# Moving row scaling, stores and shared units in a one-core attention and mixture-of-experts kernel

**Profile.** The page is one execution under the profiler, slowest core; times in us unless marked ns, Lnnn a source line. Parts: engine busy times, 40 slices in busy tenths (PEclk is TensorE's granted clock), DMA queues, the critical chain, the costliest instruction groups (busy, mean ns, idle before and its releaser), DMA issues.

```text
span 1684.4 us, 18561 instructions
## 1 busy us (share of the span) xinstructions
PE 1474.3 (88%) x7000; PEld 1037.0 (62%) x7000; DVE 671.4 (40%) x1328; ACT 367.3 (22%) x657; POOL 349.3 (21%) x382
## 2 busy tenths in 40 slices
PE   5849999977999999999879788988799999999990
PEld 4527888866888888888666566666444444444430
DVE  3336665544433232142447666675311111111114
ACT  3323222213431222212323222221111111111010
POOL 1001111111224214234213212121112222222210
PEclk9979999996999999989989888898799999999995
DMA  7956344344322001011104102236469999999958
GB/s 229 363 204 165 94 108 124 82 122 135 95 68 75 7 25 51 0 39 66 38 28 163 69 32 69 82 113 231 169 244 384 400 401 398 395 400 400 396 171 305
DMA packets 121298, 292.17 MB, mean 173 GB/s; under 512 B 19200, under 2 KB 36608, under 8 KB 121216
## 3 DMA queue, kind: packets, MB, share of 16 engines
q1 hardware_dynamic: 100976, 248.83, 41.5%
q0 software_dynamic: 7168, 16.78, 4.1%
q10 hardware_dynamic: 13072, 25.43, 4.0%
HBM read 240.41 MB, written 50.59 MB: 173 GB/s over the span
## 4 chain that ended last, share of the span: by engine, by line
PE 59%; DVE 9%; DMA 4%; POOL 2%; issue 2%; ACT 2%; SPq 0%; DVEq 0%; POOLq 0%; ACTq 0%
PE sc L1399 10%; PE acc L1420 5%; PE acc L1377 5%; PE tb L102 5%; PE tb L103 4%; PE tb L104 4%; PE acc L102 4%; PE acc L103 4%; PE acc L104 4%; PE acc L1373 2%; PE sc L102 2%; PE sc L104 2%; PE sc L103 2%; DMA o_parts<-sums_d 1%; PE tb L1388 1%
## 5 line engine op out<-in xcount | busy, mean ns | idle before, releaser
L1100 POOL TENSOR_TENSOR f_h_lo<-f_h,f_h_hi 128x512 fp32r<-128x512 f32 x64 | 82.6, 1290 | 297.1 <-ACT f_h_hi L1522 297.1
L1829 DVE TENSOR_TENSOR e_h<-e_sg,sc 128x384 f32<-128x384 f32 x32 | 17.7, 554 | 255.3 <-PE sc L1399 255.3
L102 PE MATMUL tb<-f_xt_hi,up_hi 128*128 128x512 f32 x256 | 106.1, 414 | 4.8 <-DVE a_kbd L1772 2.5
L1420 PE MATMUL acc<-e_wd,e_ht 128*64 128x512 f32 x384 | 89.5, 601 | 23.1 <-DVE e_ht L1832 23.1
L103 PE MATMUL tb<-f_xt_hi,up_lo 128*128 128x512 f32 x256 | 104.2, 407 | 0.0
L104 PE MATMUL tb<-f_xt_lo,up_hi 128*128 128x512 f32 x256 | 104.0, 406 | 0.0
L102 PE MATMUL acc<-dn_hi,f_h_hi 128*128 128x512 f32 x256 | 100.0, 391 | 0.0
L104 PE MATMUL acc<-dn_lo,f_h_hi 128*128 128x512 f32 x256 | 99.7, 389 | 0.0
L103 PE MATMUL acc<-dn_hi,f_h_lo 128*128 128x512 f32 x256 | 99.6, 389 | 0.0
L1741 DVE TENSOR_TENSOR f_h<-f_relu 128x512 f32<-128x512 f32 x64 | 44.1, 689 | 130.8 <-ACT f_relu L1518 121.4
L97 POOL TENSOR_TENSOR e_carriers<-ident 1x1 f32<-1x1 f32 x64 | 23.8, 371 | 326.4 <-ACT e_y L1589 321.3
(11 more groups left out here) (243 smaller groups left out, 3361.6 us busy)
## 6 DMA issues: line engine op xcount, KB each, us to landing
e_wg<-in_L_ffn_w_gate SPq DMA_DIRECT2D x64, 768.0 KB, 11.1
e_wu<-in_L_ffn_w_up SPq DMA_DIRECT2D x64, 768.0 KB, 14.3
e_wd<-in_L_ffn_w_down SPq DMA_DIRECT2D x64, 768.0 KB, 14.2
v_hi_d<-f_v2hi ACTq DMA_DIRECT2D x16, 512.0 KB, 4.6
v_lo_d<-f_v2lo ACTq DMA_DIRECT2D x16, 512.0 KB, 6.0
a_v_hi<-v_hi_d SPq DMA_DIRECT2D x16, 512.0 KB, 6.6
a_v_lo<-v_lo_d SPq DMA_DIRECT2D x16, 512.0 KB, 10.0
o_parts<-sums_d SPq DMA_DIRECT2D x16, 512.0 KB, 7.6
```

The lines of the kernel that those rows point to most:

```text
L102: pe.matmul(out, l_hi, r_hi, start=first, stop=False)
L1100: pool.tensor_tensor(h_lo[:, c % 2, :], h_f[:, :], h_hi[:, c % 2, :].bitcast(F32), ALU.subtract)\
L1420: mm = pe.matmul(yb[c, :], ht[:, t, c], wd[(2 * q + j) % NSLOT][:, t, :], start=(t == 0), stop=(t == IT - 1))
```

**Timings so far.**

| | before |
|---|---|
| median of 3 | 1687.11 us (1683.26 to 1689.84) |
| the profiled execution, its own time | 1686.39 us |
| its span, first to last instruction | 1684.4 us |
| TensorE busy | 1474.3 us, 88% |
| VectorE busy | 671.4 us, 40% |
| ScalarE busy | 367.3 us, 22% |
| GpSimd busy | 349.3 us, 21% |
| mean granted TensorE clock | 0.933 |

**Reference program.**

```
# x: 4 sequences x 512 tokens x 512; ctx: 4 x 64 x 128; each _ref adds to the residual stream
x = x + _L0_xattn_ref(_layernorm(x), ctx_512, ...)
x = x + _L0_ffn_ref(_layernorm(x), ...)      # 512 -> 2048 -> 512, relu squared, plus x @ expert_weight, then layer norm
x = x + _L1_xattn_ref(_layernorm(x), ctx_512, ...)   # 16 heads of 32, 64 keys per sequence
x = x + _L1_ffn_ref(_layernorm(x), ...)
return x

# _L1_ffn_ref: 64 experts, top 4 of 64 per token, 64 slots per expert, and a shared expert
logits = xf @ w_router.T
top_vals, top_idx = jax.lax.top_k(logits, K)
w_tok = jax.nn.softmax(top_vals, axis=-1)
...
x_ec = xf[tok_ec]
g = jax.nn.silu(jnp.einsum('ech,ehi->eci', x_ec, w_gate))
u = jnp.einsum('ech,ehi->eci', x_ec, w_up)
y = jnp.einsum('eci,eih->ech', g * u, w_down)
combined = jnp.zeros_like(xf).at[tok_ec.reshape(-1)].add((y * w_ec[..., None]).reshape(-1, h))
sg = jax.nn.silu(xf @ w_sh_gate)
su = xf @ w_sh_up
combined = combined + sg * su @ w_sh_down
```

**Change tried.** Rows are scaled (r_scale) one step later than their statistics; their stores, and those of the residual sums, are issued by ScalarE ahead of its copy of the turned rows, no longer by SyncE. In the dense stage the closing layer norm of a block moves into the next block, and its affine part comes one place ahead of the final addition. In the second attention the scaling and turning of the next block's rows is spread over more steps. The shared expert's up and down weights are loaded earlier and lie elsewhere, as do two of its work tiles. In the pairs the next pair's tokens are turned after the hidden values; the first three pairs get no shared unit, and pairs 5, 10, 15, 20 and 25 get two.

```diff
-EXPERT_AT = {6: 0, 8: 1, 10: 2, 12: 3}
+EXPERT_AT = {7: 0, 9: 1, 11: 2, 13: 3}
...
+            if b > 0 and c == 0:
+                out += [("y_stats", b - 1, st) for st in range(ST)]
+            if b > 0 and c == 1:
+                out += [("y_scale", b - 1, st) for st in range(ST)]
             if b > 0 and 1 <= c < 1 + ST:
-                out.append(("f_fin", b - 1, c - 1))
+                out.append(("f_aff", b - 1, c - 1))
+            if b > 0 and 2 <= c < 2 + ST:
+                out.append(("f_fin", b - 1, c - 2))
...
-            out += [(kind, b, st) for kind in ("f_sum", "y_stats", "y_scale") for st in range(ST)]
+            out += [("f_sum", b, st) for st in range(ST)]
...
+        n = g - ST - 2
+        if n >= 0 and n % M < ST:
+            out.append(("r_scale", n // M, n % M))
...
+        for b in range(1, NB):
+            out += [("x", b, k) for k, lag in enumerate((-1, 0, 1, 2)) if g == (b - 1) * M + lag]
...
-            out += [("a_stats", b, g - first + 5)] if b >= 1 and 0 <= g - first + 5 < ST else []
-            out += [("a_scale", b, st) for st in range(ST)] if b >= 1 and g == first - 1 else []
-            out += [("x", b, k) for k, lag in enumerate((-1, 0, 1, 1)) if b >= 1 and g == first + lag]
+            if b >= 2:
+                out += [("a_stats", b, st) for st, lag in enumerate((-6, -5, -5, -4)) if g == first + lag]
+                out += [("a_scale", b, st) for st, lag in enumerate((-3, -3, -2, -2)) if g == first + lag]
+            elif b == 1:
+                out += [("a_scale", b, st) for st, lag in enumerate((-4, -3, -2, -2)) if g == first + lag]
...
-        for lag, kinds in ((4, ("rt",)), (3, ("r_exp", "rc")), (2, ("rl",)), (1, ("rx",)), (0, ("r_stats", "r_scale"))):
+        for lag, kinds in ((4, ("rt",)), (3, ("r_exp", "rc", "r_w")), (2, ("rl",)), (1, ("rx",)), (0, ("r_stats",))):
...
-    plan += [("res", LAST, M - 1), ("r_stats", LAST, 3), ("r_scale", LAST, 3), ("rx", LAST, 2), ("rl", LAST, 0),
-             ("unit", 0), ("rx", LAST, 3), ("r_exp", LAST, 0), ("rc", LAST, 0), ("rl", LAST, 1), ("unit", 1),
-             ("rt", LAST, 0), ("r_exp", LAST, 1), ("rc", LAST, 1), ("unit", 2), ("rt", LAST, 1), ("slots",)]
-    plan += [("unit", n) for n in range(3, 6)] + [("xg", 0)]
+    plan += [("r_scale", LAST, 2), ("res", LAST, M - 1), ("r_stats", LAST, 3), ("rx", LAST, 2), ("unit", 0),
+             ("r_scale", LAST, 3), ("rx", LAST, 3), ("rl", LAST, 0), ("unit", 1), ("r_exp", LAST, 0), ("rc", LAST, 0),
+             ("r_w", LAST, 0), ("rl", LAST, 1), ("rt", LAST, 0), ("unit", 2), ("r_exp", LAST, 1), ("rc", LAST, 1),
+             ("r_w", LAST, 1), ("unit", 3), ("rt", LAST, 1), ("slots",), ("unit", 4), ("unit", 5), ("xg", 0)]
     unit = 6
     for q in range(QS):
-        plan += [("e_gate", q), ("e_up", q)] + ([("xg", q + 1)] if q + 1 < QS else [])
-        for _ in range(2 if q in (0, 1) else 1):
+        plan += [("e_gate", q), ("e_up", q)]
+        for _ in range(0 if q < 3 else 2 if q % 5 == 0 and q < QS - 2 else 1):
             plan.append(("unit", unit))
             unit += 1
-        plan += [("ht", q), ("ey", q)]
+        plan += [("ht", q)] + ([("xg", q + 1)] if q + 1 < QS else []) + [("ey", q)]
...
-    swg, swu, swd = at("s_wg", 154, [P, KT, EI]), at("s_wu", 52, [P, KT, EI]), at("s_wd", 58, [P, IT, D])
-    s_h, s_sg = at("s_h", 182, [P, IT, S]), at("s_sg", 188, [P, S])
+    swg, swu, swd = at("s_wg", 154, [P, KT, EI]), at("s_wu", 34, [P, KT, EI]), at("s_wd", 40, [P, IT, D])
+    s_sg, s_h = at("s_sg", 182, [P, S]), at("s_h", 184, [P, IT, S])
...
-                    sp.wait_ge(res_done, n + 1)
-                    sp.dma_start(sums_d[n * P:(n + 1) * P, :], a_xr[:, st, :]).then_inc(a_stored[st], 16)
...
-                elif kind == "r_scale":
-                    n = u[1] * ST + u[2]
-                    sp.wait_ge(rn_done, n + 1)
-                    sp.dma_start(xn_d[n * P:(n + 1) * P, :], rn[:, n % 2, :]).then_inc(xn_stored[n % 2], 16)
...
                 elif kind == "rx":
                     b, st = u[1], u[2]
+                    n = b * ST + st
+                    act.wait_ge(rn_done, n + 1)
+                    act.dma_start(xn_d[n * P:(n + 1) * P, :], rn[:, n % 2, :]).then_inc(xn_stored[n % 2], 16)
+                    act.dma_start(sums_d[n * P:(n + 1) * P, :], a_xr[:, st, :]).then_inc(a_stored[st], 16)
                     act.wait_ge(t_full, full(u))
...
-                            act.wait_ge(rn_done, NT)
-                            for st in range(ST):
-                                act.wait_ge(a_stored[st], NB * 16)
+                            act.wait_ge(a_stored[0], NB * 16)
                         act.activation(s_sg[:, :], source, ACT.Silu).then_inc(u_act, 1)
...
+                    if UNITS[n][1] == 0:
+                        dve.wait_ge(a_stored[i + 1], NB * 16)
                     dve.tensor_tensor(s_h[:, i, :], s_sg[:, :], acc[:, 1 + n % 3, :], ALU.mult).then_inc(u_dve, 1)
```

More of the change, by code:

```diff
@@ L678, in step @@
             out += [("q", b, i) for i, lag in enumerate((2, 4, 5, 6)) if g == first + lag]
-            out += [("a_stats", b, g - first + 5)] if b >= 1 and 0 <= g - first + 5 < ST else []
-            out += [("a_scale", b, st) for st in range(ST)] if b >= 1 and g == first - 1 else []
-            out += [("x", b, k) for k, lag in enumerate((-1, 0, 1, 1)) if b >= 1 and g == first + lag]
+            if b >= 2:
[3 more added lines that the diff above has]
+                out += [("a_scale", b, st) for st, lag in enumerate((-4, -3, -2, -2)) if g == first + lag]
         return out
     def ending(g):
[L686 to L689, removed]
+        out = {-1: [("f_sum", LAST, st) for st in range(ST)] + [("y_stats", LAST, 0), ("y_stats", LAST, 1)],
+               0: [("y_stats", LAST, 2), ("y_stats", LAST, 3)],
+               1: [("y_scale", LAST, 0), ("y_scale", LAST, 1)], 2: [("y_scale", LAST, 2), ("y_scale", LAST, 3)]}.get(g, [])
+        return out + [(kind, LAST, g - lag) for kind, lag in (("f_aff", 1), ("f_fin", 2)) if 0 <= g - lag < ST]
     def routing(g):
         out = []
-        for lag, kinds in ((4, ("rt",)), (3, ("r_exp", "rc")), (2, ("rl",)), (1, ("rx",)), (0, ("r_stats", "r_scale"))):
+        for lag, kinds in ((4, ("rt",)), (3, ("r_exp", "rc", "r_w")), (2, ("rl",)), (1, ("rx",)), (0, ("r_stats",))):
             n = g - ST - 1 - lag
@@ L817, in main_block @@
     wg, wu, wd = [], [], []
-    for s, kb in enumerate((64, 16, 82, 100, 126, 34, 162)):
+    for s, kb in enumerate((64, 16, 82, 100, 126, 46, 162)):
         wg.append(at(f"e_wg{s}", kb, [P, KT, EI]))
@@ L1039, in _ @@
                     n = b * ST + st
-                    sp.wait_ge(res_done, n + 1)
-                    sp.dma_start(sums_d[n * P:(n + 1) * P, :], a_xr[:, st, :]).then_inc(a_stored[st], 16)
[L1042 to L1047, removed]
-                elif kind == "r_scale":
-                    n = u[1] * ST + u[2]
-                    sp.wait_ge(rn_done, n + 1)
-                    sp.dma_start(xn_d[n * P:(n + 1) * P, :], rn[:, n % 2, :]).then_inc(xn_stored[n % 2], 16)
+                    if st >= 2 and n + ST - 2 < NT:
+                        sp.wait_ge(a_stored[(n - 2) % ST], ((n - 2) // ST + 1) * 16)
+                        load_a_xr(n + ST - 2)
+                elif kind == "rl" and u[2] == 1 and u[1] + 1 < NB:
+                    for n in (u[1] * ST + 2, u[1] * ST + 3):
+                        sp.wait_ge(a_stored[n % ST], (n // ST + 1) * 16)
+                        load_a_xr(n + ST)
                 elif kind == "s" and u[1:] == (LAST - 1, M - 1):
@@ L1061, in _ @@
                     load_down(1)
+                    sp.dma_start(swu[:, :, :], d["L1_ffn_w_sh_up"].rearrange("(p k) i -> p k i", p=P)).then_inc(sh_ld, 16)
+                    sp.dma_start(swd[:, :, :], d["L1_ffn_w_sh_down"].rearrange("(t p) o -> p t o", p=P))\
+                        .then_inc(sh_ld, 16)
                 elif kind == "s" and u[1:] == (LAST, M - 1):
@@ L1070, in _ @@
                     sp.wait_ge(pv_done, STEPS)
-                    sp.dma_start(swu[:, :, :], d["L1_ffn_w_sh_up"].rearrange("(p k) i -> p k i", p=P)).then_inc(sh_ld, 16)
-                    sp.dma_start(swd[:, :, :], d["L1_ffn_w_sh_down"].rearrange("(t p) o -> p t o", p=P))\
-                        .then_inc(sh_ld, 16)
                     sp.wait_ge(zero_stored, 16)
@@ L1135, in _ @@
                     r_mom.rstd(pool, u[1] * ST + u[2])
-                elif kind == "f_fin":
+                elif kind == "f_aff":
                     affine(u[1], u[2])
@@ L1161, in _ @@
                                        ALU.mult).then_inc(pay_done, 1)
-                elif kind == "r_exp":
+                elif kind == "r_w":
                     n = 2 * u[1] + u[2]
@@ L1365, in shared @@
                     pe.wait_ge(res_done, LAST * ST + 2 + n)
-                    pe.wait_ge(sh_ld, (16, 48, 48)[n])
+                    pe.wait_ge(sh_ld, 48)
                 if n == 0:
@@ L1553, in _ @@
```

(7 more changed lines are left out.)

**Outcome.** Run time went down by 2.4%.

The changed kernel took 1643.4 us (median of 4, 1643.02 to 1646.79), against 1685.18 us for the kernel before (median of 4). The ratio is 0.9759, 95% interval 0.9722 to 0.9796. The span of the profiled execution fell from 1684.4 to 1641.0 us, by 43.4.

What follows compares the result with a forecast made beforehand. TensorE was taken to set the pace in every changed stage, with full DMA limiting the pairs' gain. Attention 15, end of routing 15 and pairs 12 sum to 42 us off 1687: 1645 us, range 1627 to 1664.

Steps and rivals of the forecast that it cites:

- The end of the routing: Stretch ending the routing: ScalarE's store queue and a silu needing only the oldest store save 15 of 18 us.
- The silu's part: End of routing: first silu waits 15.8 us for stores of sums; the copy queued behind it holds TensorE 10.6 us.
- The stores' part: End of routing: row scaling waits for a store, costing TensorE 7.4 us; ScalarE's queue avoids standing behind expert loads.
- The second attention: Second attention: spread scaling and separated row scaling together save 15 us.
- the spreading of that scaling: Second attention: scaling over earlier steps removes most of TensorE's 15.1 us wait for the next block's scaled rows.
- the late row scaling: Second attention: separated row scaling saves VectorE short waits on GpSimd; counted within the stage's 15 us.
- The pairs: Pairs: about 19 us from hiding the wait, but only about 12 us earlier end because DMA engines are full.
- the bound: Pairs: a full DMA stream of some 382 us at 397 GB/s can't shrink; TensorE waits for weights late.
- the moved units: Pairs: moving units removes no TensorE work; three pairs without a unit meet a new wait, under 1 us each.
- The hiding: Pairs: turning the next tokens in the gap hides TensorE's 23.1 us wait for copied hidden values, about 19 us net.
- What was forecast to stay: Dense stage and last additions: should stay as they are.
- The way to a slower kernel: ScalarE delays softmax and copies about 2 us per row tile, 32 us in all: about 1705 us; chance slower 0.03.

**Why the time was forecast well, and which steps were wrong.**

The kernel went from 1685.2 to 1643.4 us, ratio 0.9759; 1645 had been forecast, with a range of 1627 to 1664. The main cause is that idle time of TensorE went away in three places, with its work unchanged: 11.9 us in the stretch between attention and the pairs, 9.7 in the second attention and 13.0 in the pairs. That is 34.6 of the 43.4 us by which the profiled execution became shorter. In the first two the same work also took 4.4 and 3.8 us less, at a higher granted clock, which the forecast hadn't counted. In all the three stages fell by 16.3, 13.5 and 12.9 us, by the profiles; the forecast had 15, 15 and 12. That the sum came so close is in good part luck, since two of its three terms rested on wrong steps.

**The end of the routing: the waits were right.** The forecast said that ScalarE's first silu waited for the last store of the sums and held up the copy behind it, that the row scaling waited for a store behind expert loads, and that of the 18 us that TensorE lost by it 15 would go. TensorE's two waits, 10.6 and 7.4 us, fell to nothing and 3.0; the row scaling itself still waits for stores, 4.9 us in two pieces against 6.4 in one. The silu's part made alone in the kernel before took its stretch from 56.0 to 45.6 us and the total 11.2 us down. The stores' part undone alone in the changed kernel took the stretch from 39.7 to 49.7 and 48.4 us in two profiles, with the row scaling waiting 8.3 and 7.1 us for a store; the medians rose by 0.4 and 6.7 us. So in the total the silu's wait is the surer part. With both undone in the changed kernel the stretch took 53.4 us, so together they make 13.7 of the 16.3 us; the other 2.6 lie with the rest of the new order, which wasn't tried alone. The Trainium skill's page "DMA: Bandwidth & Descriptors", section "Queues, rings and completion order", says that a DMA engine takes turns among the queues that have work, a packet from each. The traces agree in the outcome, though they don't show the single turns: around this stretch the stores of scaled rows landed in 8.4 us (median of four) on ScalarE's queue and in 12.4 to 13.1 (three profiles) on SyncE's, behind the loads.

The gain there was larger than the idle time that went: 11.9 us of idle and 4.4 of busy time. The granted clock of the stretch rose from 0.79 to 0.96 of full speed, between the levels 1.2 and 2.4 GHz. In the changed kernel a unit of eight matmuls close behind a wait of 3.0 us took 5.22 us, the same kind in the midst of work 3.70. The clock went with the waits in all eleven profiles: in the five whose longest wait of TensorE in the stretch was 8.1 to 10.6 us the clock was 0.79 to 0.85 and TensorE was busy 35.1 to 37.2 us; in the six whose longest was 2.6 to 3.0 us it was 0.96, and TensorE was busy 32.7 to 32.8 us.

**The second attention: the wait was mis-sized.** The forecast took 15 us for the stage: most of TensorE's wait of 15.1 us for the next block's scaled rows, by the spreading of that scaling, and short waits of VectorE on GpSimd, by the late row scaling. The wait did go (0.5 us left), and the stage did shrink by 13.5 us. But with the scaling grouped again, and all else of the change kept, the kernel took 1648.8 us, 5.4 more (with overlapping intervals), and in its profile TensorE's idle time in the stage rose from 33 to 34.6 (eight profiles) to 40.9 us, not to the 43.0 and 43.8 of two profiles with the order of before. The spreading is worth about 7 us of idle time. Part of the wait only changed its name: 12.0 us behind VectorE's split of the probabilities stand at the folding of the output weights into the values, where none were listed, and are gone when the scaling is grouped; all TensorE's listed waits for that split are 20.8 us with the scaling spread and 12.7 with it grouped. VectorE is as busy either way (212.3 and 213.1 us), so the listed wait was only an upper limit of the gain. The late row scaling gave nothing: VectorE's waits on GpSimd ahead of the row scaling were 15.1 us before and 14.3 after, 14 each time, and with the row scaling back in its early place the stage took 298.9 us and the kernel 1641.1. That the term still came near 13.5 is luck: some 2 to 3 us of idle time, and 3.8 us of TensorE's busy time in the one pair of profiles, belong to parts not tried alone and to the granted clock (0.90 before, 0.92 after).

**The pairs: the bound was wrong.** The forecast had TensorE's 23.1 us wait for the copied hidden values nearly all hidden by the turning of the next tokens, about 19 us net; it then cut this to 12, by a step that it didn't work out, because the stream of weight loads, with the DMA engines full at 397 GB/s, would set the end, with TensorE waiting for weights late in the stage. It gave the moved units nothing. The hiding is the cause: with the tokens turned in the old place the pairs took 414.0 us, against 400.3 with the change and 413.2 before, and the kernel 1655.6. But its size was off. The turning keeps TensorE at work for 0.65 us, but its first 0.16 us overlap the end of the turning ahead of it, so of the usual gap of 0.65 us 0.17 stay; in all 8.1 us of the 23.1 are left. Less the 2.0 us of new waits in the three pairs without a unit, 13.0 us were gained. The loads did not cut it. No wait for a load stands in the changed kernel's trace, and with a sixth of the reloaded bytes left out the loads landed in 6.5 to 10.0 us instead of 21.7 to 23.4, while the pairs took the same 400.3 us. Two errors, a wait taken as wholly hidden and a bound that didn't bind, happened to cancel: 12 was forecast, 12.9 measured. But the bound was near. The last load of up's weights was issued at 1558.5 us and landed 24.2 us later, 2.1 us before the last gate began (1584.9); before the change it was 10.1 us ahead. So a change that hid the remaining 8.1 us too would meet the loads; that is an estimate from these times.

The late wait for weights that was forecast does exist one step away. With the units back in the first two pairs, the last four gates waited 3.3 us for up's weights, and the pairs took 402.3 us. The first pairs run shorter without units: the first pair's down is loaded again 10.1 us after its gate begins (1206.62 less 1196.49), 15.0 us before the change (1242.93 less 1227.89) and 14.6 with the units back. That head start of 4.5 us is more than the 2.1 us to spare at the end, which fits the waits without it. So moving units, which removes no work of TensorE, is worth 2 us of the stage.

Of a full DMA share, the Trainium skill's "Perfetto Trace Analysis", section "Identifying the Most-Contended Engine", says that the occupancy of 16 DMA engines is misleading. The trace agrees: the share was 0.98 and 0.91 in two runs whose pairs took the same 400.3 us.

**What was forecast to stay.** The dense stage fell by 4.3 us in this pair of profiles, but with the changed order it took 456.9 to 461.4 us over the profiles and with the order of before 461.2 and 459.3; that isn't clear of the spread. The way to a slower kernel, ScalarE held up by 32 store issues, did not come about: the issues from 1100 us on took 0.33 to 0.50 us each, and the attention with ScalarE's stores (298.9 to 305.5 us) was about as long as with SyncE's (298.6 to 303.2).

**What to carry to other kernels.**

Before calling a stream of loads the bound because the DMA share is full, look for a wait on a load at the engine that sets the pace, and compare the time to landing with the time until use; here 23 us in a ring of seven slots cost nothing, with 2.1 us to spare at the last gate. Short work whose inputs are ready belongs in the gap behind a hand-off to another engine, but it hides only as long as it runs. A wait on an engine that has other work to do can come back in part under another name, so take it as an upper limit. And a wait for "all stores" in an engine's order of work holds up everything behind it (10.6 us of TensorE's time here), which a change of buffer addresses, with the waits that follow from them, can mend.

**What the runs showed of the hardware.**

The same code took different times in different executions, with the granted clock. The second attention of the changed kernel took 305.5 us at a granted clock of 0.92, and the same code, in the kernel with only the shared units put back, 299.3 at 0.94; the idle times were 34.1 and 33.8 us, and the difference is busy time, 271.40 against 265.47 us. The part ahead of the dense stage, untouched by every kernel here, ended between 391.5 and 405.8 us. The pairs, at a granted clock of 1.00, repeated to 0.1 us where their order was the same. So small differences were to be read from idle time and from stages at full clock, and the totals of single executions could not carry them.
